# The last pass of a graph block: the scaled mean formed on GpSimd, the constant of the denominators added on ScalarE

## The diff under test

GpSimd, which forms rstd, now also multiplies it with the mean and then with -1, in two operations; VectorE's operation for that goes. The addition of 1e-6 to the eight denominators goes from VectorE to ScalarE, as an activation with a bias, between the copy of the transposed y and the copy of the transposed gates. The numbers computed are the same.

```diff
--- before.py
+++ after.py
@@ -1068,7 +1068,7 @@
         x2 = w.sb("x2", [PT, U, D])
         qt = [w.sb(f"qt{i}", [P, 2, C * PT], F32R) for i in "hl"]
         stat, mv, var, rstd = w.sb("stat", [PT, 6]), w.sb("mv", [PT, 2, 2]), w.sb("var", [PT, 1]), w.sb("rstd", [PT, 2])
-        shift = w.sb("shift", [PT, 2])
+        product, shift = w.sb("product", [PT, 1]), w.sb("shift", [PT, 2])
         y = w.sb("y", [PT, 2, D])
         yt = [w.sb(f"yt{i}", [P, 2, C * PT], F32R) for i in "hl"]
         top, top_i, top_f = w.sb("top", [PT, U, 8]), w.sb("top_i", [PT, U, 8], U32), w.sb("top_f", [PT, J, 2])
@@ -1081,6 +1081,8 @@
         res = w.sb("res", [PT, J, D])
         b_ty, b_tq, b_mix, b_ts, b_w1, b_w2 = (w.ps(n) for n in ("b_ty", "b_tq", "b_mix", "b_ts", "b_w1", "b_w2"))
         one_set, w2_in = w.sem("one_set"), w.sem("w2_in")
+        product_done, eps_set, eps_done = w.sem("product_done"), w.sem("eps_set"), w.sem("eps_done")
+        eps = w.sb("eps", [PT, 1])
         zeroed, expert_set, w_in, w_hi, w_lo, expert_done = (w.sem(n) for n in ("zeroed", "expert_set", "w_in", "w_hi", "w_lo", "expert_done"))
         p_in, q_in, x_in, o_out = ([w.sem(f"{n}{i}") for i in range(2)] for n in ("p_in", "q_in", "x_in", "o_out"))
         relu_done, ss_done, floor_done, rnorm_done, h_done, xh_done = (w.sem(n) for n in (
@@ -1148,8 +1150,10 @@
             pool.memset(w2_raw[:, HC, :], 0.0).then_inc(zeroed, 1)
             pool.memset(b1_raw[:, :], 0.0).then_inc(zeroed, 1)
             pool.memset(sh[:, :, :], 0.0).then_inc(zeroed, 1)
+            pool.memset(eps[:, :], DEN_EPS).then_inc(eps_set, 1)
             pool.iota(expert_i[:, :], pattern=[[1, NE]], base=0, channel_multiplier=0).then_inc(expert_set, 1)
             pool.wait_ge(zeroed, 4)
+            pool.wait_ge(eps_set, 1)
             pool.wait_ge(expert_set, 1)
             for i in range(2):
                 pool.memset(one_raw[i * S:i * S + 1, :], 1.0).then_inc(one_set, 1)
@@ -1166,6 +1170,12 @@
 
                     need(pool, y_done, n - 1)
                     pool.tensor_tensor(rstd[:, r:r + 1], var[:, :], k.minus_half[0:PT, 0:1], ALU.pow).then_inc(rstd_done, 1)
+                    pool.wait_ge(rstd_done, n + 1)
+                    need(pool, shift_done, n)
+                    pool.tensor_tensor(product[:, :], mv[:, r, 0:1], rstd[:, r:r + 1], ALU.mult).then_inc(product_done, 1)
+                    pool.wait_ge(product_done, n + 1)
+                    alone(pool, w.pool_waited)
+                    pool.tensor_scalar(shift[:, r:r + 1], product[:, :], -1.0, None, ALU.mult).then_inc(shift_done, 1)
 
                 n, jn = s + 2, (j + 2) % J
                 if ok(n):
@@ -1187,7 +1197,7 @@
                 if ok(n):
                     pool.wait_ge(q_in[j % J // 2], 32 * (group(n, j % J) + 1))
 
-                    need(pool, den_done, 2 * (n - 2) + 1)
+                    need(pool, den_done, n - 1)
                     pool.tensor_tensor(weighted[:, j % 2, :], qin[:, j % J, :], k.ksum[:, :], ALU.mult).then_inc(weighted_done, 1)
             steps(pool, body)
 
@@ -1260,6 +1270,7 @@
         @block.scalar
         def _(act):
             act.activation(bp[:, :], k.bp[:, :], ACT.Copy).then_inc(w_hi, 1)
+            act.wait_ge(eps_set, 1)
             act.wait_ge(one_set, 2)
             act.activation(one[:, :], one_raw[:, :], ACT.Copy).then_inc(w_hi, 1)
 
@@ -1317,6 +1328,11 @@
 
                     need(act, hid_full, n - 1)
                     act.activation(yt[0][:, slot2(j - 1), :], b_ty[:, 0:C * PT], ACT.Copy).then_inc(ty_hi, 1)
+                t = s + 3
+                if ok(t):
+                    act.wait_ge(den_done, t + 1)
+                    need(act, rden_done, t)
+                    act.activation(den_eps[:, :], den[:, :], ACT.Identity, bias=eps[:, 0:1]).then_inc(eps_done, 1)
                 n = s - (U - 1)
                 if ok(n):
                     act.wait_ge(ts_full, n + 1)
@@ -1405,17 +1421,10 @@
                         dve.tensor_tensor(of[:, :, :], expert[:, :].unsqueeze(1).broadcast_to(wide), top_f[:, :, which].unsqueeze(2).broadcast_to(wide),
                                           ALU.is_equal).then_inc(score_step, 1)
 
-                m, rm = s - 1, slot2(j - 1)
-                if ok(m):
-                    dve.wait_ge(rstd_done, m + 1)
-
-                    need(dve, y_done, m - 1)
-                    dve.scalar_tensor_tensor(shift[:, rm:rm + 1], mv[:, rm, 0:1], -1.0, rstd[:, rm:rm + 1],
-                                             ALU.mult, ALU.mult).then_inc(shift_done, 1)
-
                 t, jt = s + 3, (j + 3) % J
                 if ok(t):
                     dve.wait_ge(weighted_done, t + 1)
+                    need(dve, eps_done, t)
                     dve.tensor_reduce(den[:, :], weighted[:, jt % 2, :].rearrange("p (h r) -> p h r", h=H), AX.X, ALU.add).then_inc(den_done, 1)
                 if gate:
                     dve.wait_ge(tanh_done, n + 1)
@@ -1439,16 +1448,13 @@
                 if gate:
                     dve.wait_ge(score_step, done + 6)
                     dve.scalar_tensor_tensor(ex[:, :, :], th[:, :, :], 1.0, gap_inv[:, :, :], ALU.add, ALU.mult).then_inc(score_step, 1)
-                if ok(t):
-                    dve.wait_ge(den_done, 2 * t + 1)
-                    dve.tensor_scalar(den_eps[:, :], den[:, :], DEN_EPS, None, ALU.add).then_inc(den_done, 1)
                 if gate:
                     dve.wait_ge(score_step, done + 7)
 
                     need(dve, ts_full, n - U + 1)
                     dve.tensor_tensor(sh[:, four, FE:FG], ex[:, :, :], chosen[:, :, :], ALU.mult).then_inc(score_step, 1)
                 if ok(t):
-                    dve.wait_ge(den_done, 2 * t + 2)
+                    dve.wait_ge(eps_done, t + 1)
 
                     need(dve, qn_done, t)
                     dve.reciprocal(rden[:, :], den_eps[:, :]).then_inc(rden_done, 1)
```

## The program it belongs to

```python
xn = layernorm(x)
# attention with polynomial features: phi = (z @ G1 * (z @ G2) / 8) ** 2, 8 heads of 64 features
ksum = phi_k.sum(axis=2)
den = einsum('bhqr,bhr->bhq', phi_q, ksum) + 1e-6
mix = (einsum('bhqr,bhrd->bhqd', phi_q, kv) / den[..., None]) @ Wp + bp
x = x + gnn(xn, src, dst) + mix           # gnn: 3 layers, rows normalised to length 1
y = layernorm(x)                          # (x - m) / sqrt(v + 1e-5)
gate = softmax(y @ Wg); top 2 of 8 experts, weights normalised
x = x + sum_e score_e * (gelu(y @ W1[e] + b1[e]) @ W2[e] + b2[e])
```

## The kernel as it stood

| | |
|---|---|
| median of three runs | 2834.71 us (2828.86 to 2834.98) |
| profiled execution, its own time | 2843.36 us |
| its span | 2841.5 us |
| busy in the span: TensorE, VectorE, ScalarE, GpSimd | 91%, 61%, 37%, 41% |
| busy from 2500 to 2800 us: TensorE, VectorE, ScalarE, GpSimd | 282.02, 291.31, 163.53, 155.03 us |
| granted TensorE clock there | 1.00 |
| from 2180 us to the end, TensorE waited for the difference on VectorE (L1475) | 26.6 us in 25 waits |
| from 2180 us to the end, TensorE waited for y of ScalarE (L1304) | 15.8 us in 16 waits |
| ScalarE, activation of 125 x 32 (L1286), mean | 221 ns |

### Profiler output for the unedited kernel

One profiled execution on the slowest core, in us unless ns is written; L12 is line 12 of the kernel. 1 busy time (PEld: TensorE's weight loads), 2 busy tenths in 40 slices (PEclk: granted clock), 3 DMA queues, 4 the chain that ended last, 5 costly groups with the idle time before them and its releaser, 6 DMA issues. The chain is left out here.

```text
span 2841.5 us, 46597 instructions
## 1 busy us (share of the span) xinstructions
PE 2572.4 (91%) x13418; PEld 2146.4 (76%) x13418; DVE 1735.1 (61%) x4108; ACT 1055.3 (37%) x2000; POOL 1159.1 (41%) x1423
## 2 busy tenths in 40 slices
PE   6999999999999999776999786999784999999998
PEld 5888888888888888654788664888663877877776
DVE  4555455554545454354555453555455999999996
ACT  2232323232332323232344332444234555555553
POOL 3343444334433534253222352222445655555551
PEclk9999999999999999888999897999896999999999
DMA  4222212321132112353777654777545344434431
GB/s 137 59 75 87 70 58 65 94 72 58 58 101 73 58 58 87 74 124 61 233 238 238 203 94 116 238 238 239 143 73 134 124 124 123 130 122 132 127 117 51
DMA packets 147022, 334.18 MB, mean 118 GB/s; under 512 B 61815, under 2 KB 61879, under 8 KB 144191
## 3 DMA queue, kind: packets, MB, share of 16 engines
q1 hardware_dynamic: 107264, 302.24, 35.1%
q0 software_dynamic: 39680, 31.02, 6.3%
HBM read 153.69 MB, written 179.25 MB: 117 GB/s over the span
## 5 line engine op out<-in xcount | busy, mean ns | idle before, releaser
L558 DVE SCALAR_TENSOR_TENSOR a_ztl<-a_ring,a_zb,a_zth 128x500 fp32r<-128x500 f32 x160 | 116.4, 738 | 348.6 <-ACT a_zth L471 348.6
L87 PE MATMUL l_pp<-w_self_h,l_hth 128*125 128x512 f32 x640 | 266.8, 417 | 0.4 <-DVE l_htl L870 0.3
L89 PE MATMUL a_ring<-a_xth,a_w_lo 128*128 128x500 f32 x640 | 254.3, 397 | 0.0
L87 PE MATMUL a_ring<-a_xth,a_w_hi 128*128 128x500 f32 x640 | 249.6, 390 | 4.2 <-issue 4.2
L89 PE MATMUL l_pp<-w_self_h,l_htl 128*125 128x512 f32 x640 | 253.3, 396 | 0.0
L88 PE MATMUL l_pp<-w_self_l,l_hth 128*125 128x512 f32 x640 | 252.8, 395 | 0.0
L88 PE MATMUL a_ring<-a_xtl,a_w_hi 128*128 128x500 f32 x640 | 249.3, 389 | 0.0
L875 DVE TENSOR_TENSOR l_pout<-l_pp,bias 125x512 f32<-125x512 f32 x160 | 110.7, 692 | 213.2 <-PE l_pp L89 213.2
L493 ACT ACTIVATE a_gz<-a_ring 125x256 f32<-125x256 f32 x320 | 122.1, 382 | 302.0 <-PE a_ring L89 301.8
L887 ACT ACTIVATE l_h<-l_pin,l_rnorm 125x512 f32<-125x512 f32 x160 | 115.8, 723 | 263.4 <-POOL l_rnorm L850 263.4
L848 POOL TENSOR_SCALAR l_floor<-l_ss 125x1 f32<-125x1 f32 x160 | 38.3, 239 | 393.8 <-DVE l_junk L862 393.8
(11 more groups left out here) (232 smaller groups left out, 7699.9 us busy)
## 6 DMA issues: line engine op xcount, KB each, us to landing
l_pin<-kept_p SPq DMA_DIRECT2D x80, 448.0 KB
kept_h<-l_h SPq DMA_DIRECT2D x80, 448.0 KB
kept_p<-l_pout SPq DMA_DIRECT2D x80, 448.0 KB
a_x<-in_x SPq DMA_DIRECT2D x20, 896.0 KB
kept_h<-a_xn SPq DMA_DIRECT2D x40, 448.0 KB
kept_p<-a_pout SPq DMA_DIRECT2D x40, 448.0 KB
kept_phi_q<-a_phq SPq DMA_DIRECT2D x40, 448.0 KB
d_pin<-kept_p SPq DMA_DIRECT2D x40, 448.0 KB
```

Of the source, the lines that this page charges most:

```text
L87: pe.matmul(out, a_hi, b_hi, start=first, stop=False)
L89: return pe.matmul(out, a_lo, b_hi, start=False, stop=last)
L558: dve.scalar_tensor_tensor(zt[1][:, m, :], ring[m][:, 0:GT], zb[:, i, m:m + 1], zt[0][:, m, :].bitcast(F32), ALU.add, ALU.subtract).then_i ...
```

## On the chip

Slower: a run takes 3.1% more time than it did.

The changed kernel takes 2922.02 us (2921.41 to 2924.28) against 2834.85 us (now the median of four runs), a ratio of 1.0311 with a 95% interval of 1.0293 to 1.0330: slower by 87 us.

A forecast was written before the change was run, and what follows sets the result against it. Three steps in four of the last pass were taken as bounded by TensorE, the routing step by VectorE. 60 steps x 1.3 us, less 13 us of hidden waits, gave +65 us: 2900 us, between 2868 and 2925.

The forecast's parts named there:

- What bounds the pass: Last pass: three steps in four bounded by TensorE, one, with the routing of four tiles, by VectorE; TensorE's waits 42.4 us.
- The main step: VectorE's reciprocal, ahead of x2, waits for ScalarE's addition behind the copy of transposed y: x2 1.05 us later each ordinary step.
- GpSimd's two operations: On GpSimd, 0.2 us each and a gap, delaying rnorm and ScalarE's chain by about 0.5 us; 0.25 us added per step.
- the half: Of the 0.5 us delay to rnorm and ScalarE's chain up to the copy, only 0.25 us was added to the step.
- The routing step: The step with routing loses 0.3 us and gets it back, as y no longer waits behind the routing.
- The sum: 60 steps x 1.3 us = 78 us, less some 13 us for earlier waits that now hide: +65 us.
- 13 us for old waits that now hide: Some 13 us taken off the 78 us, for waits of the kernel before that would now hide.
- The way in which it could have become faster: Reciprocal's wait falls where VectorE waited anyway; TensorE's 42 us of waits vanish, about 2793 us; chance of faster 0.05.

The follow-up runs named there:

- ScalarE's part alone: Against the changed kernel, GpSimd's two operations go and VectorE again forms the scaled mean; ScalarE still adds the constant: 2898.74 us, ratio 1.0201.

## Review

### Why the prediction was right, and which terms were mis-sized

**What bounds the pass.** It was said that three steps in four are TensorE's and the routing step is VectorE's. So it was: TensorE was busy for 7.48 of the 7.48 us of an ordinary step before, and for 7.98 of the 9.91 us of a routing step, in which VectorE was busy for 9.74 us.

**The main step: the reciprocal on VectorE, which stands ahead of x2, would wait for ScalarE's addition, which stands behind the copy of the transposed y.** Right, and the main cause of the loss. In the changed kernel the reciprocal waits for the addition in 75 steps, 165.3 us together, and TensorE's wait for VectorE's last difference goes from 26.6 to 92.6 us. With ScalarE's addition alone the kernel took 2898.74 us, 64 us over before. With the addition moved ahead of h (the scaled rows of the graph layer) in ScalarE's order, and nothing else altered, the changed kernel took 2841.69 us instead of 2922.02; with the reciprocal moved behind the aggregate instead, 2846.33 us. Two different cuts of the same dependence each return 76 to 80 of the 87 us, so it is the order, not the work. The size was put at 1.05 us a step; with ScalarE's part alone an ordinary step grew by 0.92 us.

**GpSimd's two operations: put at 0.2 us each, 0.5 us of delay to rnorm, half of it, 0.25 us, on the step.** The delay was about right, the half was not. Once the reciprocal waits for ScalarE, a step is a closed ring: GpSimd from VectorE's aggregate to h, ScalarE from h to the reciprocal, VectorE from the reciprocal to the next aggregate. The ring passes a delay on nearly whole. In the fourth step of a group h began 2.73 us behind the aggregate with ScalarE's part alone and 3.35 us behind it in the changed kernel, 0.62 us later, and the step grew by 0.54 us (8.40 to 8.94 us); that is 23 us of the total. The two operations themselves took 201 and 644 ns in the mean, where floor, of the negation's shape, takes 221. The negation is held up by VectorE's product qn: it starts at 2526.02, 0.06 us after VectorE began qn (2525.96 to 2526.64), and ends at 2526.72, just behind it. But that hold-up isn't new, it fell on rnorm before, which took 800 ns then and 572 ns in the changed kernel. With the two operations placed behind rnorm, the negation took 240 ns, rnorm took the hold-up back (767 ns), and the kernel fell to 2877.26 us. Without ScalarE's part the two operations cost nothing that can be measured (2832.85 us): ordinary steps get 0.2 us longer, but the routing step gets 1.25 us shorter.

**The routing step: put at no change.** Wrong by 0.6 us in the kernel's favour: 9.90 to 9.30 us. The two effects were named, but the gain was taken for as large as the loss. The loss of 0.3 us came as forecast: with ScalarE's part alone the routing step went from 9.90 to 10.20 us. The gain was 0.9 us: with VectorE's own scaled mean gone, y no longer waits behind the routing, and began 4.04 us behind the aggregate in the changed kernel, against 4.95 us before. The hold-ups of VectorE's routing operations moved: before, its two comparisons took 904 and 926 ns in the mean, in the changed kernel 184 and 182, but the operation that forms ex went from 177 to 1139 ns.

**The sum: 60 steps x 1.3 us, less 13 us for old waits that now hide, 65 us.** The ordinary steps grew by 1.34, 1.46 and 1.45 us (7.77 to 9.11, 7.48 to 8.94, 7.49 to 8.94), 4.25 us in a group of four; less 0.6 us for the routing step, 3.65 us, times 20 groups, 73 us; the pass grew by 78.5 us in the two profiles, the rest being groups whose routing step was short before and the first ten steps (90.6 us against 76.6). The 13 us were not there to be hidden: TensorE's waits for VectorE and for y rose from 42 to 106 us, and the step after the routing lost nearly as much as the others. So the errors ran both ways. Two made the sum too large: the reciprocal's wait by 8 us (1.05 for 0.92 us in 60 steps) and the routing step by 12 us. Two made it too small: GpSimd's part by 17 us (0.25 for 0.54 us) and the 13 us taken off. With these put right the sum is 75 us and not 65. The predicted 2900 us was 22 us low, and that it lay inside its range of 2868 to 2925 us owes something to terms that offset each other.

**The way in which it could have become faster: VectorE 78 us lighter, TensorE's waits of 42 us gone, 2793 us.** VectorE did become lighter, 88 us by the page. But even with the new wait cut away, by adding the constant ahead of h, the kernel was no faster than before: the time was 2841.69 us, a ratio of 1.0007 (0.9989 to 1.0026). TensorE's two waits didn't vanish, they were still 32.2 us of the 42.4. In the profile the mean step fell by 0.16 us (8.14 to 7.98) and the first ten steps cost 5.6 us more; why, stays open. Ordinary steps were TensorE's already, and they grew by 0.2 us (7.48 to 7.70), while y began some 0.6 us later in them (3.97 us behind the aggregate, 3.36 us before).

**The shape of the loss** wasn't foreseen as such. The prediction added delays to a step that TensorE sets; what came about is the ring of GpSimd (3.67 us), ScalarE (3.40 us) and VectorE (2.19 us), 9.26 us round in one step, in which TensorE has no part. From 2500 to 2800 us TensorE was busy for 86% of the time, and no other engine for more than 75%. This is also why the half was wrong.

### What to carry to other kernels

An operation moved to another engine takes on the order of that engine: before moving one, ask what stands ahead of it there, and what stands behind its consumer on the engine it left. Here 0.3 us of work behind a copy that depends on the current step's y held back the whole end of VectorE's step. In a software pipeline look for a ring (engine A waits for B, B for C, C for A within one step): it shows as every engine idle for part of each step and the same few waits in all steps, a further delay in it comes back nearly whole in each step (here 0.62 us to h, 0.54 us on the step), and it is opened by moving one operation to where its engine waits anyway.

### What the runs showed of the hardware

A tiny operation of VectorE or GpSimd can be held up for the whole length of the other engine's operation. Timeline of the kernel before, a step with routing:

```profile
2498.53 1.37 POOL L1184 TENSOR_TENSOR d_xh<-d_xin,d_h 125x512 f32<-125x512 f32 x1
2498.66 1.29 DVE L1405 TENSOR_TENSOR d_is_first<-d_expert,d_top_f 125x32 f32<-125x32 f32 x1
2499.87 1.29 POOL L1191 TENSOR_TENSOR d_weighted<-d_qin,ksum 125x512 f32<-125x512 f32 x1
2499.88 1.33 DVE L1405 TENSOR_TENSOR d_is_second<-d_expert,d_top_f 125x32 f32<-125x32 f32 x1
```

Each comparison ends with the GpSimd operation that began before it (2499.95 and 2499.90; 2501.21 and 2501.16), and the mean of the first was 184 ns in the changed kernel, where they meet none of GpSimd's large operations. The other way round, GpSimd's negation in the changed kernel waits out VectorE's qn (0.70 us instead of 0.24 us). The Trainium skill says in "SBUF — State Buffer", section "SBUF: two separate sides", that the two engines share a port pair as an exclusive lock, that a VectorE operation with two inputs in SBUF needs it against a GpSimd operation that reads SBUF, and that whichever starts first keeps it for the whole instruction. These rows agree on the order and on the length of the hold-up. Another pair of the kernel before does not:

```profile
2530.66 0.56 POOL L1176 TENSOR_TENSOR d_rnorm<-d_floor,minus_half 125x1 f32<-125x1 f32 x1
2530.69 0.69 DVE L1400 TENSOR_TENSOR d_qn<-d_qin,d_rden 125x512 f32<-125x512 f32 x1
```

GpSimd's tiny rnorm began first, and neither was held up. So it was in 37 of the 42 steps from 2200 to 2800 us in which rnorm began ahead of qn; in the other 5 rnorm took 1.13 us, and where qn began first, rnorm took 0.94 to 1.06 us. VectorE's difference that reads the transposed queries from PSUM, and its reduction den, met GpSimd's large operations without a hold-up: in that stretch the difference took 0.66 to 0.67 us, and den 0.67 to 0.68 us, whether they met one or not.

ScalarE's addition on 125 x 8 with a bias from memory took 288 ns, 67 more than the 221 of its 125 x 32 activation without one. The Trainium skill, "ScalarE: Activation LUTs", section "What ACT_TABLE_LOAD costs", puts an activation with such a bias at about 280 ns and 0.833 ns for each element. By that formula the estimate for eight elements is 287 ns; the trace agrees.
